# Bounding the indices in the indirect DMAs instead of clamping them on VectorE

## What was changed

Each of the three indirect DMAs gets a bound on its indices, held in a register that is loaded once; a row whose index is above the bound is skipped. The clamp of the neighbour codes to the valid range on VectorE goes; the lower limit stays in `write_rows`.

```diff
             pool.wait_ge(consts, POOL_CONSTS)
+            last_node = pool.to_reg(N - 1)
+            last_row = pool.to_reg(N)
...
                         out=rec_dram[:, :], out_offset=bass.IndirectOffsetOnAxis(ap=spot[:, t:t + 1], axis=0),
-                        in_=rec[:, w % 2, j], in_offset=None).then_inc(scattered[w], 16)
+                        in_=rec[:, w % 2, j], in_offset=None,
+                        bounds_check=last_node, oob_is_err=False).then_inc(scattered[w], 16)
...
-                    in_=y_out[:, r], in_offset=None).then_inc(y_stored[r], 16)
+                    in_=y_out[:, r], in_offset=None,
+                    bounds_check=last_node, oob_is_err=False).then_inc(y_stored[r], 16)
...
-                        in_offset=bass.IndirectOffsetOnAxis(ap=rec_in_u[0:n, p % RECS, col:col + 1], axis=0)).then_inc(gathered[k % FLIGHT], 16)
+                        in_offset=bass.IndirectOffsetOnAxis(ap=rec_in_u[0:n, p % RECS, col:col + 1], axis=0),
+                        bounds_check=last_row, oob_is_err=False).then_inc(gathered[k % FLIGHT], 16)
...
-            def keep_in_range(codes):
-                nc.vector.tensor_scalar(codes, codes, float(BASE - 1), float(BASE - 1 + N), ALU.max, ALU.min)
-                dve.drain()
-
...
-                        keep_in_range(got[:, first_slot(1, done):first_slot(1, done + 1)])
...
-                keep_in_range(top[:, 0:m * n])
```

## The program it belongs to

```python
q = (x @ Wq + bq).reshape(n, H, C)          # H = 4, C = 32
k = (x @ Wk + bk).reshape(n, H, C)
v = (x @ Wv + bv).reshape(n, H, C)
attn = jnp.einsum('nhc,mhc->hnm', q, k) / np.float32(np.sqrt(C))
mask = adj == 0.0
...                                          # masked softmax over m: alpha
out = jnp.einsum('hnm,mhc->hnc', alpha, v)
out = jnp.transpose(out, (1, 2, 0)).reshape(n, C * H)
x_r = x @ Ws + bs
beta = jax.nn.sigmoid(jnp.concatenate([out, x_r, out - x_r], axis=-1) @ Wb)
return beta * x_r + (1.0 - beta) * out       # then: layernorm(x + this)
```

## Where the time went without the edit

| | before |
|---|---|
| median of 3 runs | 1688.14 us (1678.36 to 1689.31) |
| the profiled execution's own time | 1678.36 us, its span 1676.5 us |
| VectorE busy | 1322.0 us (79%) |
| GpSimd busy | 1146.9 us (68%) |
| TensorE busy | 1047.7 us (62%) |
| ScalarE busy | 834.4 us (50%) |
| chain that ended last, by engine | VectorE 39%, GpSimd 15%, issue 14%, VectorE's queue 11% |
| mean granted TensorE clock | 0.744 |

### One profiled run, no edit

One profiled execution on the slowest core, in us unless ns is written; L12 is line 12 of the kernel. 1 busy time (PEld: TensorE's weight loads), 2 busy tenths in 40 slices (PEclk: granted clock), 3 DMA queues, 4 the chain that ended last, 5 costly groups with the idle time before them and its releaser, 6 DMA issues.

```text
span 1676.5 us, 20057 instructions
## 1 busy us (share of the span) xinstructions
PE 1047.7 (62%) x4708; PEld 635.8 (38%) x4708; DVE 1322.0 (79%) x3362; ACT 834.4 (50%) x1581; POOL 1146.9 (68%) x1745
## 2 busy tenths in 40 slices
PE   6405546577675376577867776777677684555554
PEld 5202424344352243344534443443344342344343
DVE  4887979888886388876877887886887888888585
ACT  3305425345563335655665567665866685341222
POOL 5265763777747775577777777777777776777773
PEclk9657666767877677787777887877788787665575
DMA  9768966778886587787699889999799897333431
GB/s 357 286 222 302 277 235 251 234 258 290 294 291 228 165 311 254 256 318 265 243 342 347 313 300 325 339 318 341 278 359 349 297 351 286 111 101 114 114 103 35
DMA packets 129220, 438.45 MB, mean 262 GB/s; under 512 B 25319, under 2 KB 60606, under 8 KB 96334
## 3 DMA queue, kind: packets, MB, share of 16 engines
q1 hardware_dynamic: 74718, 297.15, 47.8%
q0 software_dynamic: 53808, 135.83, 25.7%
q10 hardware_dynamic: 576, 4.19, 0.6%
HBM read 417.69 MB, written 19.44 MB: 261 GB/s over the span
## 4 chain that ended last, share of the span: by engine, by line
DVE 39%; POOL 15%; issue 14%; DVEq 11%; DMA 8%; PE 8%; ACT 4%; ACTq 1%; SPq 0%; POOLq 0%
POOL s_kv L739 13%; DVE s_raw L1131 6%; DVE s_kv L1129 5%; DVE s_wtop L1169 4%; DVEq L1168 4%; DMA s_d_in<-in_adj 4%; DVE s_kv L1151 3%; PE s_acc L918 3%; DVEq L1324 3%; DVE s_top L1217 2%; DMA s_adj_in<-in_adj 2%; DVE s_d_max L1335 2%; DVEq L1225 1%; PE s_ps_w L768 1%; DMA s_kv<-kv_rows,s_rec_in 1%
## 5 line engine op out<-in xcount | busy, mean ns | idle before, releaser
L739 POOL DMA_INDIRECT s_kv<-kv_rows,s_rec_in x1057 | 999.7, 946 | 419.9 <-issue 317.1
L768 PE MATMUL s_ps_w<-s_mask,s_bit_w 128*128 128x512 bf16 x1008 | 336.9, 480 | 264.3 <-ACT s_mask L940 263.6
L940 ACT ACTIVATE s_mask<-s_adj_in 128x2048 bf16<-128x2048 f32 x252 | 477.9, 1899 | 37.9 <-DMA s_adj_in<-in_adj 20.9
L918 PE MATMUL s_acc<-s_kv,ident 128*128 128x128 f32 x2114 | 319.4, 321 | 109.8 <-DVE s_kv L1151 109.7
L918 PEld LDWEIGHTS s_acc<-s_kv,ident 128*128 128x128 f32 x2114 | 310.5, 236 | 136.7 <-DVE s_kv L1151 134.0
L768 PEld LDWEIGHTS s_ps_w<-s_mask,s_bit_w 128*128 128x128 bf16 x1008 | 103.4, 113 | 465.8 <-ACT s_mask L940 344.5
L1129 DVE TENSOR_TENSOR s_kv<-s_kv,s_ps_q 128x1792 f32<-128x1792 f32 (+17 forms) x76 | 152.7, 2009 | 57.3 <-DMA s_kv<-kv_rows,s_rec_in 55.5
L973 ACT ACTIVATE s_ps_q<-s_sc 128x56 f32<-128x56 f32 (+17 forms) x76 | 16.9, 222 | 337.0 <-DVE s_sc L1142 337.0
L1131 DVE TENSOR_REDUCE s_raw<-s_kv 128x56 f32<-128x1792 f32 (+17 forms) x76 | 152.6, 2007 | 6.3 <-issue 0.9
L1151 DVE TENSOR_TENSOR s_kv<-s_kv,s_ps_q 128x1792 f32<-128x1792 f32 (+17 forms) x76 | 152.2, 2003 | 6.7 <-ACT s_ps_q L973 4.7
L1169 DVE MAX8 s_wtop<-s_words 128x8 f32<-128x512 f32 x171 | 118.8, 695 | 14.4 <-issue 0.9
(11 more groups left out here) (259 smaller groups left out, 1501.3 us busy)
## 6 DMA issues: line engine op xcount, KB each, us to landing
s_adj_in<-in_adj SPq DMA_DIRECT2D x248, 1024.0 KB, 8.2
s_kv<-kv_rows,s_rec_in POOLq DMA_INDIRECT x1057, 5.1
kv_rows<-s_kv SPq DMA_DIRECT2D x16, 512.0 KB, 7.5
s_rec_in<-node_records SPq DMA_DIRECT2D x62, 106.0 KB, 4.3
s_kv<-in_x_cols SPq DMA_DIRECT2D x4, 1024.0 KB, 8.9
s_adj_in<-in_adj ACTq DMA_DIRECT2D x4, 1024.0 KB, 12.6
s_d_in<-in_x_cols SPq DMA_DIRECT2D x8, 512.0 KB, 9.2
s_d_v<-kv_rows SPq DMA_DIRECT2D x8, 512.0 KB, 9.0
```

The lines of the kernel that those rows point to most:

```text
L739: nc.gpsimd.indirect_dma_start(out=kv[0:n, START[k] + s], out_offset=None, in_=kv_dram[:, :], in_offset=bass.IndirectOffsetOnAxis(ap=rec_i ...
L768: last = nc.tensor.matmul(w[:], bit_w[:, slab], mask[:, k % 2, s * WORD:(s + 1) * WORD], start=False, stop=(slab == SLABS - 1))
L918: last = nc.tensor.matmul(acc[:, c * D:(c + 1) * D], ident[:], kv[:, START[k] + s, D:2 * D], start=(s == 0), stop=(s == SIZES[k] - 1))
L940: nc.scalar.activation(mask[:, q % 2], adj_in[:, q % ADJ_RING], ACT.Sign, accum_out=edges[:, t, h:h + 1]).then_inc(masked, 1)
```

## Timing with the edit

New time over old: 1.0097, so slower.

The changed kernel took 1698.73 us (median of 5 runs, 1695.23 to 1701.44), the kernel before in the same comparison 1685.94 us (5 runs, 1678.36 to 1689.31). The ratio is 1.0097, with a 95% interval of 1.0073 to 1.0120: a small loss, clear of the noise. The profiled execution took 1692.9 us with a span of 1691.1 us, against a span of 1676.5 us before. The mean granted TensorE clock is 0.747, against 0.744, hardly a difference.

What follows compares the result with a forecast made beforehand. GpSimd was taken as the limit from 700 to 1300 us, VectorE from 170 to 400 us. Clamps removed and bounds added cancel: 1688 - 4 + 4 = 1688 us, with 8 chances in 10 for 1674 to 1775 us.

Steps and rivals of the forecast that it cites:

- The price of the check: On GpSimd, in all 1182 indirect transfers: likeliest 5 ns each, so 4 us over some 790 transfers.
- its rival: On GpSimd: 100 ns longer per transfer, 79 us over 790, kernel 1763 us; slower by over 1% got 0.40.
- The share of transfers that pay: About two thirds of 1182 transfers, some 790, lie where GpSimd sets the pace and pay in full.
- Never stands still: GpSimd, 700 to 1300 us: one instruction every 1.25 us, 0.95 us of gather and 0.30 us of issue.
- The gain of the clamps: On VectorE: removing 32 clamps, 9.6 us in all, gains about 4 us; those beside the GpSimd-bound stretch gain nothing.
- four clamps in front of the first gathers: On VectorE: with those up to 700 us, roughly half of the clamps, for about 4 us of gain.

## Afterwards

### Why the prediction missed

**Main cause.** The kernel is slower because a bounded gather keeps GpSimd busy for 997 ns instead of 946, 1057 times, and from 700 to 1300 us of the span GpSimd has no waits that could take this up: the next instruction begins 0.30 us after the last one throughout. Some 18 of the 54 us reach the end. With the bound on the gathers alone, and everything else as before, the kernel took 1700.26 us against 1683.73 (ratio 1.0107, 1.0083 to 1.0131), about the loss of the whole change (1.0097, 1.0073 to 1.0120). In that stretch GpSimd finished 461 instructions instead of 478. With the clamps removed and no bounds the kernel was faster (1672.3 us against 1683.73), and with the bounds on scatters and stores alone it took the same time (ratio 1.0000), so neither is the cause.

**The price of the check, the step that failed.** The prediction took 5 ns for a bounded transfer as likeliest, had no row for it, and let that term cancel the gain; 100 ns was its rival. The gather's price is 51 ns, half the rival's and ten times the likeliest one. It appears whole in the duration of the instruction: the median changes from 946 to 998 ns and back within one execution in which only the gathers of tiles 11 to 40 are bounded, and the gap between instructions stays at 0.30 us. The Trainium skill, in "DMA: Bandwidth & Descriptors", section "SWDGE vs HWDGE vs iDMA", says that for DMAs issued from GpSimd a processor core of that engine runs C++ to compute the descriptors. By that, a check on an index would be work of GpSimd. The trace agrees so far that the whole 51 ns lie in GpSimd's instruction; how the check is done no run here shows.

**The share of transfers that pay.** The prediction let two thirds of the 1182 transfers pay in full. Too many: with all gathers bounded, 54 us of GpSimd time became 18 us of kernel time, one third. The rows it drew on show GpSimd at the limit for the 479 instructions from 700 to 1300 us, not for 790. Bounded alone, the 387 gathers of tiles 1 to 10 (up to 640 us) cost 2.9 us out of 19.7, and the 442 of tiles 11 to 40 (about 640 to 1310 us) cost 11.1 us out of 22.5. The early ones are paid out of waits: with only those bounded, the waits for ring slots and scatter positions fell from 94.5 to 75.2 us. In the changed kernel GpSimd's waits for ring slots, scatter positions, rows to store and a record fell from 119.4 to 75.9 us. The middle ones are not absorbed where they run, but partly later. With only those bounded, GpSimd was 15 instructions behind at 1300 us (1459 against 1474; a kernel of unchanged time showed a lag of 7), some 19 us at the 1.25 us of the late, unbounded gathers, and that span ended 13.6 us later; the waits after 1300 us for a record and for rows to store had shrunk from 24.9 to 19.8 us. "Never stands still" was right for GpSimd, and still not the whole limit: in the chain of the kernel before, the gathers held only 24.4% of that stretch, beside VectorE and loads, and 48.7% afterwards. With the right price and the prediction's share, 790 x 51 ns = 40 us, the sum would have been 1688 - 4 + 40 = 1724 us, far too high. That the forecast of 1688 us came within 11 us of the measured 1698.73 is therefore partly luck: too small a price and too large a share worked against each other.

**The gain of the clamps.** The prediction counted 4 us of 9.6, since a clamp beside a GpSimd-bound stretch is worth nothing. With the clamps removed alone the kernel took 1672.3 us against 1683.73, a gain of 10.4 us (6.7 to 14). Of the 32 clamps 19 start before 700 us and 5 after 1300, so 24/32 of 9.6, or 7.2 us, lie outside the GpSimd-bound stretch; that is within the interval and 4 us isn't. So too little of the clamps was counted. Whether the 8 clamps beside the GpSimd-bound stretch bring something too is open, as the full 9.6 us is within the interval as well. The prediction also placed four clamps in front of the first gathers; only one is, at 70.0 us, with the first gather at 71.4 and the others of that tile from 72.4 to 78.2 us.

**Why it stayed under 1% nevertheless.** Most of the gathers' 54 us came out of waits. Bounds on everything cost 1.27% (1.08 to 1.45) with the clamps kept, and 0.97% (0.73 to 1.20) without them; a gain by the clamps' removal that hides part of the loss would fit, but isn't shown, as eight further executions of the changed kernel (1698.35 to 1704.18 us) overlap with those with the clamps kept (1701.16 to 1706.5). The time lay within the range, but the sum rested on a price that no row gave, and so forecast no change where the interval excludes it. Whether the clamps are worth less beside bounded gathers (0.30% against 0.62%) is left open; the difference is within its uncertainty.

### What to carry to other kernels

Before a check moves from one engine to another, multiply its price by how often each engine does it: here 32 clamps on VectorE, 9.6 us in all, were replaced by a check in each of 1057 gathers, 54 us, on an engine without slack for a third of the span. When the price of a flag isn't in any row, spend the first run on the flag alone. For what of a dearer instruction reaches the end, take neither "busy throughout" nor the share of busy time; compare how many instructions the engine has finished at the borders of the stages, and see where the lag stays and where waits take it back. A lag of 7 instructions also appeared here in a kernel whose time was unchanged, so small ones say nothing.

### What was not expected of the hardware

- The price of a bound depends on the transfer. It is 51 ns for a gather (DRAM to SBUF, 946 to 997 ns in the mean), which is paid also by the shorter ones (minimum 841 before, 884 with the bound), but 21 ns for a scatter (980 to 1001; 16 at the median, 971 to 987) and 20 ns for a store of rows (1002 to 1022), when these alone are bounded. What a bound costs when a row is skipped no run shows: the changed kernel moved the same bytes as the kernel before.
- The durations are not independent of their neighbours: with only the gathers bounded, the unbounded stores rose from 1002 to 1024 ns in the mean, while the unbounded scatters went from 980 to 986. Within the execution in which only the gathers of tiles 11 to 40 were bounded, the stores, unbounded, took 1020 ns at the median from 700 to 1300 us and 988 ns after 1400 us.
